# An attention stage with its value bias folded away, and its quantising and copying dealt out anew among VectorE, ScalarE and GpSimd

## The chip, the cores and the metric

The kernel runs on one core of a Trainium2 chip. The metric is the time of one execution on the device in microseconds, the median over several runs. The profile shows one execution of its own. TensorE's clock is given as the granted share of 2.4 GHz: 1.0 is 2.4 GHz and 0.5 is 1.2 GHz.

## The reference

It computes a small vision and text model for 32 images of 3 x 96 x 96 and 32 texts of 32 tokens. Each image gives 36 tokens (five shifted patch views, a product with a weight matrix, a layer norm over 192 features), each text 32 table rows; together 68 tokens of 192 features a batch element. Then come an attention with 12 heads of 16 features and a routed feed-forward with two banks of 128 matrices, each with a residual. What the change touches is the attention:

```
qkv = x @ qkv_w.T + qkv_b                     # x: 68 x 192 after a layer norm, per batch element
q, k, v = split into 12 heads of 16
true_scores = q @ k.T * 0.25
pred_scores = quantised(q) @ quantised(k).T    # each rounded down to a signed power of two
idx = the 32 largest pred_scores of each row
attn = softmax of true_scores at idx, 0 elsewhere
out = (attn @ v) @ proj_w.T + proj_b
```

Rows of attn add up to 1, so a bias b_v on v gives attn @ (v + b_v) = attn @ v + b_v, and after the projection the constant row b_v @ proj_w.T.

## The kernel before

The program is written out per engine, each with its own instruction stream; semaphores order them. After a start (embedding of the first images, constants, the router's embeddings) comes the attention loop. It has 34 slots, numbered b. Slots 0 to 3 and 24 to 33 are written out and 4 to 23 are a loop of four slots a turn. In slot b each engine works on several batch elements at once, in a fixed order:

- VectorE, `slot` under `block.vector`: `finish(b-3)` adds the residual into h1b (line 1302) once TensorE's projection is there. `add_bias_v(b-1)` adds the value bias to v out of PSUM (line 1276). Then `take8` four times on the predicted scores of b: 8 MAX8 (line 1288) and 8 MATCH_REPLACE8 (line 1294) each, which takes the 32 largest out of every row. Between the first two stands smax (line 1359), a row maximum of batch b-1, which waits for GpSimd. Between the second and the third stand a reciprocal, `quantise(b+1)` (lines 1263 and 1266), the scaled output o (1373) and the norm of b+2. In every second slot up to 27 it also takes the statistics of embedded patches.
- ScalarE: it copies the transposed probabilities of b-2 out of PSUM (pT, line 794, twice), the transposed norm of b+1 (xnT, 736), makes the gap from the taken scores of b-1 (807; it waits for VectorE's last step of the slot before), copies queries and keys with their bias (756), takes the exponential (814), copies oT (821), scales the norm (777) and copies both kinds of scores of b+1 (766, 769).
- GpSimd: the sum sc1 (617), `spread(b+1)`, which multiplies the queries by the head mask into block-diagonal form qbd (565, twice), sc2 = sc1 - smax (624), `rstd(b+2)`, the residual with the projection's bias hbp (557), and the last steps of the embedding in every second slot.
- TensorE: turns the probabilities (1001, twice, the second after the first pT copy) and the norm (957), queries and keys (965), attention (1011), values (976), a quarter of the embedding of four images (930, 934; up to slot 23), turns o (1020), the scores of b+1 (989: predicted ones in bf16 from eqbd and ek, true ones in fp32 from qbd and qk), the projection (1033).

The value bias and the projection's bias lie in `row_b` [128, 2, 192]. `quantise` works on raw bits: it takes the upper halves of fp32 words and masks them with 0xFF80. It makes ek from the keys, and eqbd from the spread queries qbd, 816 elements a partition.

After the attention come the routing and the two banks of expert matrices, which the change leaves alone.

Of the kernel before, what the change touches and what calls it, by code (L numbers as in the profile page):

```python
# [8 lines left out]
BF16 = mybir.dt.bfloat16  # L9
# [54 lines left out]
def build(nc, a_x, l_x, text_ids, w_shift_a, w_shift_l, w_mid_a, w_mid_l, tok_vec, tok_bias, vocab,  # L64
          w_qkv, qk_bias, row_vec, w_proj, f_know, r_know, w_route, route_bias, emb, out):
    ctx = ExitStack()
    with ctx:
# [43 lines left out]
        tok_row = sb("tok_row", [P, 2, D])  # L111
        tok_b = sb("tok_b", [HALF, 2])
        qkv = sb("qkv", [HALF, 2, 3 * D])
        qk_b = sb("qk_b", [HALF, 4])
        row_b = sb("row_b", [P, 2, D])
        wp = sb("wp", [HALF, 2, D])
        w_rt = sb("w_rt", [HALF, 2, P])
        rt_b = sb("rt_b", [P, 1])
# [21 lines left out]
        xn = sb("xn", [S, D])  # L140
        xnT = sb("xnT", [HALF, 2, 2, S])
        qk = sb("qk", [HALF, 2, 4, S])
        ek = sb("ek", [HALF, 2, S], BF16)
        qbd = sb("qbd", [HALF, 2, HH, S])
        eqbd = sb("eqbd", [HALF, 2, HH, S], BF16)
        v = sb("v", [S, 2, HEADS, HD + 1])
# [71 lines left out]
        for name in (  # L218
            "consts", "weights_in", "biases_in", "zeroed", "slots_zeroed", "ids_in", "text_in", "text_out",
            "c_memset", "c_select", "w_sum",  # L220
            "x_in", "emb_mm", "emb_turned", "emb_copied", "emb_bias", "emb_stat", "emb_aggr", "emb_rstd", "emb_eps", "ln_eps", "ln_eps2", "emb_norm", "emb_gamma", "emb_done", "emb_out",
            "hb_in0", "hb_in1", "hbr_in0", "hbr_in1", "ln_stat", "ln_aggr", "ln_rstd", "ln_done", "hbp_done", "xt_mm", "xt_copied", "qk_mm", "v_mm",
            "qk_copied", "qbd_done", "eqbd_done", "v_done", "score_mm", "score_copied",
            "topk", "dve_steps", "gap_done", "masked", "smax_done", "shifted", "exp_done", "srec_done", 
            "pt_mm", "pt_copied", "o_mm", "o_done", "ot_mm", "ot_copied", "proj_mm", "h1_done", "h1_out0", "h1_out1",
            "emb_steps", "emb_ss", "emb_root", "emb_scaled", "emb_flip", "emb_ready",
            *[f"t_in{d}" for d in range(DEPTH)], "t_stat", "t_aggr", "t_eps", "t_rstd", "t_shift", "t_norm", "t_turn", "t_xt", "t_qmm",
            "t_qd", "t_logit", "t_peak", "t_index", "t_marked", "t_exped", "t_hot", "t_seen", "t_pos", "t_placed",
            "t_weights", "fresh", "base_steps",
            "base_products", "tiles_known",  # L230
            "halves_cleared", "slot_steps0", "slot_steps1", "slots_known0", "slots_known1", "sent0", "sent1",
            *[f"got{d}" for d in range(DEPTH)], "sum_steps1", "sum_steps2", "summed1", "summed2",
            *[f"spread{d}" for d in range(DEPTH)], "r_in",
            "res_in0", "res_in1", *[f"out_done{d}" for d in range(DEPTH)], "pool_steps",
            *[f"{n}{d}" for d in range(DEPTH) for n in ("m_in", "h_in", "m_out", "m_over", "m_w")],
            *[f"{n}{r}" for r in range(2) for n in ("m_turn", "m_xt", "m_mm", "m_done")],
        ):
            S_(name)
# [272 lines left out]
        def _(pool):  # L511
# [40 lines left out]
            def residual(b, par):  # L552

                pool.wait_ge(sem[f"hbr_in{par}"], own16(b, par))
                if runs(b, 2, BATCH):
                    pool.wait_ge(sem["h1_done"], b - 1)
                nc.gpsimd.tensor_tensor(hbp[:, par, :], hbr[:, par, :], row_b[0:S, 1, :], ALU.add).then_inc(sem["hbp_done"], 1)

            def spread(b, par):

                pool.wait_ge(sem["qk_copied"], b + 1)
                if runs(b, 1, BATCH):
                    pool.wait_ge(sem["score_mm"], b)
                for g in range(2):
                    last = nc.gpsimd.tensor_tensor(
                        qbd[:, g], qk[:, par, g, :].unsqueeze(1).to_broadcast([HALF, HH, S]),
                        head_mask[:].unsqueeze(2).to_broadcast([HALF, HH, S]), ALU.mult)
                last.then_inc(sem["qbd_done"], 1)

            def embed_rstd(p):  # L570
                n = 2 * NPATCH
# [26 lines left out]

            pool.wait_ge(sem["emb_ss"], 1)
            nc.gpsimd.tensor_tensor(emb_m[:, 2:4], emb_m[:, 0:2], half_cols[:], ALU.pow).then_inc(sem["emb_root"], 1)  # L600
            pool.wait_ge(sem["biases_in"], 16 * 9)
            embed_rstd(0)
            embed_affine(0)
            rstd(0)
            spread(0, 0)
            embed_rstd(1)
            embed_affine(1)
            rstd(1)

            def slot(b, m):  # L610
# [9 lines left out]
                if runs(b, 1, BATCH):  # L620
                    pool.wait_ge(sem["smax_done"], b)
                    if runs(b, 2, BATCH):
                        pool.wait_ge(sem["exp_done"], b - 1)
                    nc.gpsimd.tensor_tensor(sc2[:], sc1[:, 1 - par], smax[:].unsqueeze(2).to_broadcast([ROWS, 8, S]),
                                            ALU.subtract).then_inc(sem["shifted"], 1)
                if runs(b, 0, BATCH - 3):
                    rstd(b + 2)
                if runs(b, 1, BATCH):
# [102 lines left out]
        def _(act):  # L731
# [16 lines left out]
            def embed_copy(p):  # L748
                act.wait_ge(sem["emb_turned"], p + 1)
                act.wait_ge(sem["emb_done"], p)  # L750
                nc.scalar.activation(tok[:], ps_vp[0:2 * NPATCH, D:2 * D], ACT.Copy).then_inc(sem["emb_copied"], 1)

            def copy_qk(b, par):
                act.wait_ge(sem["qk_mm"], b + 1)
                for o in range(4):
                    last = nc.scalar.activation(qk[:, par, o, :], ps_front[0:HALF, (2 + o) * S:(3 + o) * S],
                                                ACT.Identity, bias=qk_b[:, o:o + 1])
                last.then_inc(sem["qk_copied"], 1)
# [37 lines left out]
            def slot(b, m):  # L796
                par = m % 2
                front = runs(b, 0, BATCH - 2)
                attended = runs(b, 2, BATCH + 1)
                if attended:  # L800
                    copy_pt(b - 2, 0)
                if front:
# [116 lines left out]
        def _(pe):  # L919
# [60 lines left out]
            def scores(b, par):  # L980
# [3 lines left out]
                for bank2, lhs in ((ps_pred, eqbd), (ps_true, qbd)):  # L984
                    for g in range(2):
                        flat = lhs[:, g].rearrange("p h s -> p (h s)")
                        rhs = ek[:, g, :] if lhs is eqbd else qk[:, par, 2 + g, :]
                        for c in range(4):
                            last = nc.tensor.matmul(bank2[g][0:ROWS, c * S:(c + 1) * S], flat[:, c * ROWS:(c + 1) * ROWS],
                                                    rhs, start=True, stop=True)  # L990
# [48 lines left out]
                embed(0, k)  # L1039
            pe.wait_ge(sem["biases_in"], 16 * 9)  # L1040
            pe.wait_ge(sem["emb_scaled"], 1)
            nc.tensor.transpose(bank[5][:, 0:P], emb_s[:].rearrange("p r d -> p (r d)"), ident[:]).then_inc(sem["emb_flip"], 1)
            pe.wait_ge(sem["emb_ready"], 1)
            embed_turn(0, 0, 0)
            embed(1, 0)
# [187 lines left out]
        def _(dve):  # L1233
# [24 lines left out]
            def quantise(b, par):  # L1258

                dve.wait_ge(sem["qk_copied"], b + 1)  # L1260
                if runs(b, 1, BATCH):
                    dve.wait_ge(sem["score_mm"], b)
                nc.vector.tensor_scalar(ek[:].bitcast(U16), qk[:, par, 2:4, :].bitcast(U16)[:, :, 1::2], 0xFF80, None,
                                        ALU.bitwise_and)
                dve.wait_ge(sem["qbd_done"], b + 1)
                nc.vector.tensor_scalar(eqbd[:].rearrange("p g h s -> p (g h s)").bitcast(U16),
                                        qbd[:].rearrange("p g h s -> p (g h s)").bitcast(U16)[:, 1::2], 0xFF80, None,
                                        ALU.bitwise_and).then_inc(sem["eqbd_done"], 1)

            def add_bias_v(b, par):  # L1270

                dve.wait_ge(sem["v_mm"], b + 1)
                if runs(b, 2, BATCH):
                    dve.wait_ge(sem["o_mm"], b - 1)
                    dve.wait_ge(sem["proj_mm"], b - 1)
                nc.vector.tensor_tensor(v[:, par, :, 0:HD], ps_vp[0:S, 0:D].rearrange("p (h c) -> p h c", h=HEADS),
                                        row_b[0:S, 0, :].rearrange("p (h c) -> p h c", h=HEADS), ALU.add).then_inc(sem["v_done"], 1)

            def take8(b, par, r):

# [43 lines left out]
            nc.vector.reciprocal(emb_m[:, 6:8], emb_m[:, 4:6]).then_inc(sem["emb_steps"], 1)  # L1324
            dve.wait_ge(sem["emb_steps"], 3)
            for r in range(2):
                last = nc.vector.tensor_scalar(emb_s[:, r, :], emb_n[:, r, :], emb_m[:, 6 + r:7 + r], None, ALU.mult)
            last.then_inc(sem["emb_scaled"], 1)
            dve.wait_ge(sem["emb_flip"], 1)
            dve.wait_ge(sem["fresh"], 2)  # L1330
            nc.vector.tensor_copy(emb_t[0:DS, 0:NE], bank[5][0:DS, 0:P])
            nc.vector.tensor_copy(emb_t[DS:P, NE:2 * NE], bank[5][DS:P, 0:P]).then_inc(sem["emb_ready"], 1)

# [8 lines left out]
            def slot(b, m):  # L1342
# [5 lines left out]
                embeds = par == 1 and runs(b, 0, BATCH - 5)  # L1348
                if runs(b, 3, BATCH + 1):
                    finish(b - 3, 1 - par)  # L1350
                if back:
                    add_bias_v(b - 1, 1 - par)
                if take:
                    dve.wait_ge(sem["score_copied"], b + 1)
                    plain()
# [248 lines left out]
def lay_out(x, x_txt, L0_tok_W, L0_tok_b, L0_tok_gamma, L0_tok_beta, L0_txt_weight, L0_attn_qkv_w,  # L1604
# [14 lines left out]
    for s, (ra, ca) in enumerate([(2, 2), (2, 0), (0, 2), (0, 0)]):  # L1619
# [9 lines left out]
        "a_x": a_x, "l_x": l_x, "text_ids": x_txt.astype(np.int32).reshape(8, P).T,  # L1629
        "w_shift_a": w_shift_a, "w_shift_l": w_shift_l, "w_mid_a": w_mid_a, "w_mid_l": w_mid_l,  # L1630
        "tok_vec": rows(L0_tok_gamma, L0_tok_beta), "tok_bias": L0_tok_b.reshape(2, HALF).T, "vocab": L0_txt_weight,
        "w_qkv": split(L0_attn_qkv_w.T), "qk_bias": L0_attn_qkv_b[:2 * D].reshape(4, HALF).T,
        "row_vec": rows(L0_attn_qkv_b[2 * D:], L0_attn_proj_b), "w_proj": split(L0_attn_proj_w.T),
        "f_know": L0_ffn_f_know.reshape(NE, HALF, 2 * R).transpose(1, 0, 2), "r_know": L0_ffn_r_know.transpose(1, 0, 2),
        "w_route": split(np.concatenate([L0_ffn_W_fk, L0_ffn_W_rk], axis=1)),
        "route_bias": np.concatenate([L0_ffn_b_fk, L0_ffn_b_rk])[:, None],
# [20 lines left out]
```

## Time and profile before

| | us |
|---|---|
| time, median of 3 runs | 1201.36 |
| lowest and highest | 1199.05, 1204.85 |
| the profiled execution's own time | 1202.39 |
| its span, first to last instruction | 1200.7 |
| TensorE matmul busy | 797.4 (66%) |
| VectorE busy | 761.0 (63%) |
| GpSimd busy | 556.5 (46%) |
| ScalarE busy | 331.1 (28%) |
| mean granted clock over the span | 0.732 |

Shares over the whole span mix stages with different limits. The attention loop lies between some 55 and 530 us.

### The profile page before, as it was taken

To read this page: it belongs to the slowest core of one execution; us is meant where nothing else is said; L and a number is where in the kernel's file an instruction comes from. 1 tells how busy PE (TensorE), PEld (TensorE's weight loads), DVE (VectorE), ACT (ScalarE), POOL (GpSimd) and SP (SyncE) were. 2 spreads that over 40 slices of the span, in tenths; PEclk is the share of its full clock that TensorE was granted. 3 is DMA by queue.
4 is the path that set the end of the run, shared out by engine and by line. 5 is a ranking of instruction groups with operands and counts; after the bars stand their busy time and mean duration, and the time that the engine had idled before them with its cause. 6 is when DMAs were issued, how large, how long until landed. Compare 5 with 4: busy or idle time off the path is not lost.

```text
span 1200.7 us, 23743 instructions
## 1 busy us (share of the span) xinstructions
PE 797.4 (66%) x5829; PEld 701.6 (58%) x5829; DVE 761.0 (63%) x4775; ACT 331.1 (28%) x1042; POOL 556.5 (46%) x795
## 2 busy tenths in 40 slices
PE   4789989899989899866620038987800176759900
PEld 4788879788989888644410038987800043735900
DVE  1299999999999999924479115554534166535423
ACT  0233434343333333324410013333300032225400
POOL 3244444444444444225647741111067757774075
PEclk9778888887787755555555569999955577879955
DMA  6112433323232222010022249999893256569633
GB/s 197 33 34 101 151 112 118 114 101 111 90 111 90 91 92 91 8 29 24 10 80 79 78 142 317 332 338 293 273 394 127 94 187 205 180 193 349 200 112 95
DMA packets 83544, 173.48 MB, mean 144 GB/s; under 512 B 13840, under 2 KB 46800, under 8 KB 83312
## 3 DMA queue, kind: packets, MB, share of 16 engines
q1 hardware_dynamic: 54144, 97.91, 24.8%
q0 software_dynamic: 15184, 42.36, 11.0%
q10 hardware_dynamic: 14112, 32.12, 7.4%
q8 instruction: 29, 0.48, 0.2%
q14 instruction: 75, 0.61, 0.2%
HBM read 91.50 MB, written 80.84 MB: 144 GB/s over the span
## 4 chain that ended last, share of the span: by engine, by line
DVE 30%; PE 24%; POOL 21%; issue 16%; DMA 6%; ACT 1%; SPq 1%; DVEq 1%; POOLq 0%; ACTq 0%
DVE work L1294 14%; DVE top L1288 9%; POOL early L689 8%; PE bank L1168 6%; POOL slots_g L696 5%; POOL slots_x L681 5%; PE bank L1160 3%; PE bank L1200 2%; PE bank L1202 2%; DMA early<-in_f_know 2%; PE bank L1104 1%; PE bank L1191 1%; PE bank L930 1%; PE bank L1011 1%; PE bank L1088 1%
## 5 line engine op out<-in xcount | busy, mean ns | idle before, releaser
L1294 DVE MATCH_REPLACE8 work<-top,work 102x68 f32<-102x68 f32 x1024 | 204.4, 210 | 0.0
L1526 DVE COPY m_xT<-bank 96x256 f32<-96x256 f32 x196 | 82.3, 420 | 121.3 <-PE bank L1160 119.3
L1160 PE MATMUL bank<-ident,early 128*96 128x128 f32 x392 | 78.3, 282 | 114.9 <-DMA early<-slots_x 95.4
L1288 DVE MAX8 top<-work 102x8 f32<-102x68 f32 x1024 | 145.3, 212 | 4.2 <-ACT tru L769 2.9
L1160 PEld LDWEIGHTS bank<-ident,early 128*96 128x96 f32 x392 | 54.8, 170 | 119.3 <-issue 113.6
L1168 PE MATMUL bank<-early,m_xT 96*128 96x128 f32 x784 | 121.5, 279 | 0.0
L908 ACT ACTIVATE m_y<-bank 128x192 f32<-128x192 f32 x196 | 63.1, 330 | 207.1 <-PE bank L1202 167.3
L930 PE MATMUL bank<-xa,early 128*96 128x144 f32 x512 | 108.6, 370 | 17.3 <-DVE early L1312 16.3
L1191 PE MATMUL bank<-ident,m_h 128*128 128x128 f32 x196 | 45.3, 319 | 100.8 <-DMA m_h<-slots_g 100.4
L886 ACT ACTIVATE m_y<-bank 128x128 f32<-128x128 f32 x196 | 53.3, 277 | 207.8 <-PE bank L1168 203.6
L930 PEld LDWEIGHTS bank<-xa,early 128*96 128x96 f32 x512 | 98.9, 218 | 18.7 <-issue 16.3
L1543 DVE COPY m_xT<-bank 128x128 f32<-128x128 f32 x196 | 46.8, 286 | 94.2 <-PE bank L1191 92.9
L1168 PEld LDWEIGHTS bank<-early,m_xT 96*128 96x128 f32 x784 | 104.7, 194 | 0.2 <-DVE m_xT L1526 0.2
L1191 PEld LDWEIGHTS bank<-ident,m_h 128*128 128x128 f32 x196 | 24.0, 154 | 123.9 <-issue 105.8
L689 POOL DMA_INDIRECT early<-slots_y,s_all x68 | 65.0, 956 | 65.7 <-DMA slots_y<-m_y 39.2
L617 POOL TENSOR_TENSOR sc<-work,tru 102x544 f32<-102x544 f32 x32 | 42.6, 1333 | 92.4 <-ACT work L807 92.2
L1011 PE MATMUL bank<-v,pT 68*68 68x17 f32 x768 | 76.7, 252 | 12.1 <-ACT pT L794 12.1
L703 POOL DMA_DIRECT2D early<-slots_x x49 | 26.4, 539 | 124.5 <-PE bank L1160 122.9
L689 POOL DMA_INDIRECT early<-slots_h,s_all x68 | 65.2, 959 | 39.6 <-issue 20.4
L1011 PEld LDWEIGHTS bank<-v,pT 68*68 68x68 f32 x768 | 74.9, 198 | 14.6 <-ACT pT L794 14.6
L696 POOL DMA_INDIRECT slots_g<-g_sum,s_all x68 | 67.1, 987 | 34.8 <-issue 32.8
L681 POOL DMA_INDIRECT slots_x<-xn_all,s_all x68 | 65.7, 966 | 32.4 <-issue 19.8
(182 smaller groups left out, 1816.6 us busy)
## 6 DMA issues: line engine op xcount, KB each, us to landing
slots_x<-zero SPq DMA_DIRECT2D x28, 672.0 KB, 3.5
early<-slots_x POOLq DMA_DIRECT2D x49, 384.0 KB, 6.9
slots_y<-m_y ACTq DMA_DIRECT2D x49, 384.0 KB
slots_h<-m_y ACTq DMA_DIRECT2D x49, 256.0 KB
m_h<-slots_g SPq DMA_DIRECT2D x49, 256.0 KB, 4.2
early<-in_f_know SPq DMA_DIRECT2D x32, 384.0 KB, 6.7
r_all<-in_r_know SPq DMA_DIRECT2D x16, 768.0 KB, 17.0
slots_g<-zero SPq DMA_DIRECT2D x28, 240.0 KB, 4.4
```

The costliest lines, as they stand in the source:

```text
L681: nc.gpsimd.indirect_dma_start(slots_x, bass.IndirectOffsetOnAxis(s_all[:, 0, i, k:k + 1], 0), xn_all[:, i, :], None).then_inc(sem[f"sent{ ...
L689: nc.gpsimd.indirect_dma_start(g_in[:, i % DEPTH, k, 0:width], None, src, bass.IndirectOffsetOnAxis(s_all[:, r - 1, i, k:k + 1], 0)).then_ ...
L696: nc.gpsimd.indirect_dma_start(slots_g[part_of(i)], bass.IndirectOffsetOnAxis(s_all[:, 1, i, k:k + 1], 0), g_sum[:, i % DEPTH, 0:R], None) ...
L908: nc.scalar.activation(m_y[:, d, t, :], bank[2 + t][:, 0:D], ACT.Copy).then_inc(sem["m_done1"], 1)
L930: nc.tensor.matmul(half, wa[:, 4 * a + c, e * HALF:(e + 1) * HALF], xa[:, :, a:a + 2 * GRID - 1:2, c:c + 2 * GRID - 1:2], start=(a == 0 an ...
L1011: last = nc.tensor.matmul(ps_pt[0:S, head * (HD + 1):(head + 1) * (HD + 1)], pT[:, g, h * S:(h + 1) * S], v[:, par, head, :], start=True, ...
L1160: last = nc.tensor.transpose(turn_bank[t][0:HALF, c * P:(c + 1) * P], m_x[:, d, t, c:D:2], ident[:])
L1168: last = nc.tensor.matmul(bank[2 + t][:, 0:R], m_xT[0:HALF, t, c * P:(c + 1) * P], m_w[0:HALF, d, t, c * R:(c + 1) * R], start=(c == 0), s ...
L1191: nc.tensor.transpose(turn_bank[t][:, 0:P], m_h[:, d, t, :], ident[:]).then_inc(sem["m_turn1"], 1)
L1288: last = nc.vector.max(top8[:, c, :], work[:, par, c, :])
L1294: last = nc.vector.match_replace(work[:, par, c, :], top8[:, c, :], work[:, par, c, :], TAKEN)
L1526: nc.vector.tensor_copy(m_xT[0:HALF, t, :], turn_bank[t][0:HALF, 0:2 * P]).then_inc(sem["m_xt0"], 1)
```

## The change

The value bias no longer enters v. It is loaded beside the query and key biases (`qk_b`, now six columns), spread over 68 columns (vb), multiplied by the projection's weights on TensorE once at the start, and added to the projection's bias row. ScalarE copies v out of PSUM, at the head of its slot. VectorE quantises queries and keys in one instruction before they are spread, and GpSimd spreads the quantised queries as well. The order in GpSimd's slot is sum, spread, sc2, `spread_quantised`, rstd.

```diff
-        qk_b = sb("qk_b", [HALF, 4])
-        row_b = sb("row_b", [P, 2, D])
+        qk_b = sb("qk_b", [HALF, 6])
+        vb = sb("vb", [HALF, 2, S])
+        row_b = sb("row_b", [P, D])
-        ek = sb("ek", [HALF, 2, S], BF16)
+        eqk = sb("eqk", [HALF, 4, S], BF16)
 # GpSimd
+            def spread_quantised(b):
+
+                pool.wait_ge(sem["eqk_done"], b + 1)
+                for g in range(2):
+                    last = nc.gpsimd.tensor_tensor(
+                        eqbd[:, g], eqk[:, g, :].unsqueeze(1).to_broadcast([HALF, HH, S]),
+                        head_mask[:].unsqueeze(2).to_broadcast([HALF, HH, S]), ALU.mult)
+                last.then_inc(sem["eqbd_done"], 1)
-            pool.wait_ge(sem["biases_in"], 16 * 9)
+            pool.wait_ge(sem["bias_folded"], 1)
             spread(0, 0)
+            spread_quantised(0)
+                if runs(b, 0, BATCH - 2):
+                    spread_quantised(b + 1)
                 if runs(b, 0, BATCH - 3):
                     rstd(b + 2)
 # ScalarE
+            def copy_v(b, par):
+
+                act.wait_ge(sem["v_mm"], b + 1)
+                if runs(b, 2, BATCH):
+                    act.wait_ge(sem["o_mm"], b - 1)
+                    act.wait_ge(sem["h1_done"], b - 1)
+                nc.scalar.activation(v[:, par, :, 0:HD], ps_vp[0:S, 0:D].rearrange("p (h c) -> p h c", h=HEADS),
+                                     ACT.Copy).then_inc(sem["v_done"], 1)
+                if runs(b, 1, BATCH):
+                    copy_v(b - 1, 1 - par)
                 if attended:
                     copy_pt(b - 2, 0)
 # TensorE
-                        rhs = ek[:, g, :] if lhs is eqbd else qk[:, par, 2 + g, :]
+                        rhs = eqk[:, 2 + g, :] if lhs is eqbd else qk[:, par, 2 + g, :]
-            nc.tensor.transpose(bank[5][:, 0:P], emb_s[:].rearrange("p r d -> p (r d)"), ident[:]).then_inc(sem["emb_flip"], 1)
+            nc.tensor.transpose(bank[5][:, 0:P], emb_s[:].rearrange("p r d -> p (r d)"), ident[:])
+            for c in range(2):
+                last = nc.tensor.matmul(bank[5][0:S, D:2 * D], vb[:, c, :], wp[:, c, :], start=(c == 0), stop=(c == 1))
+            last.then_inc(sem["emb_flip"], 1)
 # VectorE
-                nc.vector.tensor_scalar(ek[:].bitcast(U16), qk[:, par, 2:4, :].bitcast(U16)[:, :, 1::2], 0xFF80, None,
-                                        ALU.bitwise_and)
-                dve.wait_ge(sem["qbd_done"], b + 1)
-                nc.vector.tensor_scalar(eqbd[:].rearrange("p g h s -> p (g h s)").bitcast(U16),
-                                        qbd[:].rearrange("p g h s -> p (g h s)").bitcast(U16)[:, 1::2], 0xFF80, None,
-                                        ALU.bitwise_and).then_inc(sem["eqbd_done"], 1)
-            def add_bias_v(b, par): ...
+                nc.vector.tensor_scalar(eqk[:].bitcast(U16), qk[:, par].bitcast(U16)[:, :, 1::2], 0xFF80, None,
+                                        ALU.bitwise_and).then_inc(sem["eqk_done"], 1)
+            nc.vector.tensor_copy(vb[:], qk_b[:, 4:6].unsqueeze(2).to_broadcast([HALF, 2, S])).then_inc(sem["emb_scaled"], 1)
+            nc.vector.tensor_tensor(row_b[0:S, :], row_b[0:S, :], bank[5][0:S, D:2 * D], ALU.add).then_inc(sem["bias_folded"], 1)
             nc.vector.tensor_copy(emb_t[0:DS, 0:NE], bank[5][0:DS, 0:P])
-                if back:
-                    add_bias_v(b - 1, 1 - par)
```

## Rows read from the trace of the kernel before

**Rows 1.** The profile's page, its head:

```profile
span 1200.7 us, 23743 instructions
```

**Rows 2.** Busy time by stretch: slots 4-24, 25-30, 17, 18; columns as headed.

```profile
core 0: us, PE busy (x) PEld busy (x) DVE busy (x) ACT busy (x) POOL busy (x), PEclk, DMA share, GB/s
111.15:411.32 300.17, 272.67 (x2268) 259.02 (x2268) 286.26 (x2236) 114.47 (x335) 139.33 (x231) 0.81 0.30 109
411.32:497.56 86.24, 79.81 (x504) 71.81 (x505) 84.21 (x635) 32.82 (x92) 36.75 (x58) 0.51 0.20 71
297.18:311.65 14.47, 13.96 (x99) 13.11 (x97) 14.09 (x110) 4.93 (x15) 6.42 (x11) 0.65 0.10 38
311.65:325.11 13.46, 13.04 (x106) 12.65 (x107) 13.26 (x106) 4.55 (x14) 6.83 (x11) 0.75 0.46 170
```

**Rows 3.** Waits, 200 to 440 us: total, times, longest.

```profile
DVE h1b L1302 <- issue: 5.4, 3, 2.0
```

**Rows 4.** Order of time, ScalarE and TensorE, slots 17-19: start, length, what.

```profile
295.42 0.53 ACT L794 ACTIVATE pT<-bank 68x408 f32<-68x408 f32 x1
...
310.11 0.82 PE L1033 MATMUL bank<-wp,oT 96*68 96x192 f32 x4
...
311.50 0.52 ACT L794 ACTIVATE pT<-bank 68x408 f32<-68x408 f32 x1
...
324.16 0.82 PE L1033 MATMUL bank<-wp,oT 96*68 96x192 f32 x4
...
325.54 0.52 ACT L794 ACTIVATE pT<-bank 68x408 f32<-68x408 f32 x1
...
335.56 0.82 PE L1033 MATMUL bank<-wp,oT 96*68 96x192 f32 x4
```

**Rows 5.** Order of time, VectorE, ScalarE and GpSimd at the head of slot 18.

```profile
311.65 0.34 DVE L1302 TENSOR_TENSOR h1b<-bank,hbp 68x192 f32<-68x192 f32 x1
...
311.89 0.30 ACT L736 ACTIVATE xnT<-bank 96x136 f32<-96x136 f32 x1
311.91 0.34 DVE L1276 TENSOR_TENSOR v<-bank,row_b 68x192 f32<-68x192 f32 x1
...
312.05 0.77 ACT L807 ACTIVATE work<-work,gap_col 102x544 f32<-102x544 f32 x1
...
313.11 1.33 POOL L617 TENSOR_TENSOR sc<-work,tru 102x544 f32<-102x544 f32 x1
...
314.81 0.71 DVE L1359 TENSOR_REDUCE smax<-sc 102x8 f32<-102x544 f32 x1
```

**Rows 6.** Groups by shape, 200 to 440 us: busy us, mean ns, idle before.

```profile
L557 POOL TENSOR_TENSOR hbp<-hbr,row_b 68x192 f32<-68x192 f32 x17 | 10.0, 586 | 0.0
...
L1266 DVE TENSOR_SCALAR eqbd<-qbd 96x816 uint16<-96x816 uint16 x17 | 9.6, 567 | 0.0
...
L1263 DVE TENSOR_SCALAR ek<-qk 96x136 uint16<-96x136 uint16 x17 | 3.1, 183 | 0.0
```

**Rows 7.** Order of time, slot 29, by engine: ScalarE, TensorE, GpSimd, VectorE.

```profile
468.62 0.51 ACT L794 ACTIVATE pT<-bank 68x408 f32<-68x408 f32 x1 [0.65 <-PE bank L1001]
...
472.38 2.84 PE L1011 MATMUL bank<-v,pT 68*68 68x17 f32 x24
...
477.52 0.87 PE L989 MATMUL bank<-ek,eqbd 96*102 96x68 bf16 x8
...
481.01 1.49 PE L1033 MATMUL bank<-wp,oT 96*68 96x192 f32 x4
...
473.62 1.69 POOL L565 TENSOR_TENSOR qbd<-qk,head_mask 96x408 f32<-96x408 f32 x2 [2.28 <-ACT qk L756]
475.28 1.09 POOL L624 TENSOR_TENSOR sc<-sc,smax 102x544 f32<-102x544 f32 x1
...
475.40 1.05 DVE L1263 TENSOR_SCALAR ek<-qk 96x136 uint16<-96x136 uint16 x1
```

**Rows 8.** Order of time at the start of the kernel.

```profile
32.56 0.29 DVE L1332 COPY emb_t<-bank 64x128 f32<-64x128 f32 x1
...
34.31 0.33 PE L946 MATMUL bank<-ident,tokT 96*72 96x96 f32 x2 [2.08 <-ACT tokT L744]
```

More of the change, by code:

```diff
@@ L222, in build @@
             "hb_in0", "hb_in1", "hbr_in0", "hbr_in1", "ln_stat", "ln_aggr", "ln_rstd", "ln_done", "hbp_done", "xt_mm", "xt_copied", "qk_mm", "v_mm",
-            "qk_copied", "qbd_done", "eqbd_done", "v_done", "score_mm", "score_copied",
+            "qk_copied", "eqk_done", "eqbd_done", "bias_folded", "v_done", "score_mm", "score_copied",
             "topk", "dve_steps", "gap_done", "masked", "smax_done", "shifted", "exp_done", "srec_done",
@@ L556, in residual @@
                     pool.wait_ge(sem["h1_done"], b - 1)
-                nc.gpsimd.tensor_tensor(hbp[:, par, :], hbr[:, par, :], row_b[0:S, 1, :], ALU.add).then_inc(sem["hbp_done"], 1)
+                nc.gpsimd.tensor_tensor(hbp[:, par, :], hbr[:, par, :], row_b[0:S, :], ALU.add).then_inc(sem["hbp_done"], 1)
             def spread(b, par):
@@ L564, in spread @@
                 for g in range(2):
-                    last = nc.gpsimd.tensor_tensor(
+                    nc.gpsimd.tensor_tensor(
                         qbd[:, g], qk[:, par, g, :].unsqueeze(1).to_broadcast([HALF, HH, S]),
                         head_mask[:].unsqueeze(2).to_broadcast([HALF, HH, S]), ALU.mult)
-                last.then_inc(sem["qbd_done"], 1)
+            def spread_quantised(b):
[5 more added lines that the diff above has]
+                last.then_inc(sem["eqbd_done"], 1)
             def embed_rstd(p):
@@ L1262, in quantise @@
                     dve.wait_ge(sem["score_mm"], b)
-                nc.vector.tensor_scalar(ek[:].bitcast(U16), qk[:, par, 2:4, :].bitcast(U16)[:, :, 1::2], 0xFF80, None,
-                                        ALU.bitwise_and)
-                dve.wait_ge(sem["qbd_done"], b + 1)
-                nc.vector.tensor_scalar(eqbd[:].rearrange("p g h s -> p (g h s)").bitcast(U16),
-                                        qbd[:].rearrange("p g h s -> p (g h s)").bitcast(U16)[:, 1::2], 0xFF80, None,
-                                        ALU.bitwise_and).then_inc(sem["eqbd_done"], 1)
[L1270 to L1277, printed above, removed]
+                nc.vector.tensor_scalar(eqk[:].bitcast(U16), qk[:, par].bitcast(U16)[:, :, 1::2], 0xFF80, None,
+                                        ALU.bitwise_and).then_inc(sem["eqk_done"], 1)
             def take8(b, par, r):
@@ L1326, in _ @@
             for r in range(2):
-                last = nc.vector.tensor_scalar(emb_s[:, r, :], emb_n[:, r, :], emb_m[:, 6 + r:7 + r], None, ALU.mult)
-            last.then_inc(sem["emb_scaled"], 1)
+                nc.vector.tensor_scalar(emb_s[:, r, :], emb_n[:, r, :], emb_m[:, 6 + r:7 + r], None, ALU.mult)
+            nc.vector.tensor_copy(vb[:], qk_b[:, 4:6].unsqueeze(2).to_broadcast([HALF, 2, S])).then_inc(sem["emb_scaled"], 1)
             dve.wait_ge(sem["emb_flip"], 1)
             dve.wait_ge(sem["fresh"], 2)
+            nc.vector.tensor_tensor(row_b[0:S, :], row_b[0:S, :], bank[5][0:S, D:2 * D], ALU.add).then_inc(sem["bias_folded"], 1)
             nc.vector.tensor_copy(emb_t[0:DS, 0:NE], bank[5][0:DS, 0:P])
@@ L1631, in lay_out @@
         "tok_vec": rows(L0_tok_gamma, L0_tok_beta), "tok_bias": L0_tok_b.reshape(2, HALF).T, "vocab": L0_txt_weight,
-        "w_qkv": split(L0_attn_qkv_w.T), "qk_bias": L0_attn_qkv_b[:2 * D].reshape(4, HALF).T,
-        "row_vec": rows(L0_attn_qkv_b[2 * D:], L0_attn_proj_b), "w_proj": split(L0_attn_proj_w.T),
+        "w_qkv": split(L0_attn_qkv_w.T), "qk_bias": L0_attn_qkv_b.reshape(6, HALF).T,
+        "row_vec": np.broadcast_to(L0_attn_proj_b, (P, D)), "w_proj": split(L0_attn_proj_w.T),
         "f_know": L0_ffn_f_know.reshape(NE, HALF, 2 * R).transpose(1, 0, 2), "r_know": L0_ffn_r_know.transpose(1, 0, 2),
```

## The prediction

> **What bounds the kernel now.** I read the page first, then the busy time by stretch, the groups of instructions by shape, and the order of time of single slots on ScalarE, VectorE, GpSimd and TensorE. The span is 1200.7 us [rows 1]; the change touches only the attention stage and its start, so the rest of it is taken as it is. I number the slots of the attention loop by the kernel's b and let a slot begin where VectorE adds the residual (h1b, line 1302). Slots 4 to 24 last 300.17 us together and slots 25 to 30 86.24 us. VectorE is busy 286.26 and 84.21 us of them, and TensorE 272.67 and 79.81 us, at mean granted clocks of 0.81 and 0.51 [rows 2]. So both are near full, and the reader must ask of each slot which of two loops closes last.
>
> The first loop is VectorE's own work: 13.46 us in an even slot (18) and 14.47 us in an odd one (17), which has the embedding's norm too [rows 2]. About every fourth slot VectorE sits idle ahead of h1b for "issue": 5.4 us in three times, and they are the slots at which its written loop turns round [rows 3]. I take 1.75 us each and leave it as it is.
>
> The second is the chain from ScalarE's first copy of the probabilities (pT, line 794) through TensorE's turns, products and scores to the projection (line 1033), which h1b then needs. In order of time it took 295.42 to 310.93 = 15.5 us in slot 17, 311.50 to 324.98 = 13.5 us in slot 18, and 325.54 to 336.38 = 10.8 us in slot 19 [rows 4]. The work is nearly the same; what differs is how long of each the clock is at 1.2 and how long at 2.4 GHz (0.65 in slot 17, 0.75 in slot 18, [rows 2]). Over slots 4 to 24 the chain, with its waits taken off, is of the first size 4 times, of the middle one (13.7 on average) 10 times, and 10.7 to 11.9 us 7 times. Its mean is 13.1 us, under VectorE's 14.3. It fits although some chains are longer than a slot because it may run ahead: slot 17's pT copy began 1.8 us before that slot's h1b (295.42 against 311.65 - 14.47 = 297.18 [rows 2, 4, 5]).
>
> **The change, part by part.** *VectorE.* It loses the bias add to v, which holds it from 311.91 and, like h1b at 311.65, for 0.26 us until the next may start (0.34 us of its own [rows 5]). It loses the wide quantising of eqbd, 567 ns for 816 elements; it keeps the narrow one, now for 272 elements and not 136 (183 ns) [rows 6]. A line through the two is 0.565 ns an element, so eqk takes 0.26 us. Bounds are 0.18 and 0.57. Starts follow some 0.08 us before a row's end, so the gain is 0.27 + 0.49 - 0.08 = 0.68 us a slot: 31 slots, 21 us, if nothing else moved.
>
> *ScalarE.* copy_v is put first in its slot and waits for h1_done: b - 2 means the h1b that opens this very slot. Before, ScalarE could pass to the pT copy at once. Behind the waiting instruction stand, on ScalarE: pT, xnT, the gap step (line 807), the second pT. TensorE waits for both pT copies and for xnT, GpSimd for the gap step, VectorE for GpSimd's sum. From slot 18 [rows 4, 5]: h1b ends 0.34 after the slot's start; copy_v may begin at 0.40. It is a copy of 192 elements from PSUM; xnT (136) holds ScalarE 0.16 us until the next starts, pT (408) 0.39, so 0.21 by a line between, with 0.16 and 0.39 as the bounds. pT then starts at 0.61 or later, xnT at 1.00, the gap step at 1.16.
>
> Effect one, on VectorE: gap step end 1.93, GpSimd's sum from 2.03 for 1.33 us, so smax (line 1359) may start at 3.40. VectorE is there at 3.16 - 0.27 = 2.89 [rows 5]. A new wait of 0.5 us in each slot eats most of the 0.68. Before, slot 18's sum ended 0.37 us ahead of smax.
>
> Effect two, on the second loop: it can't run ahead any more. It goes from h1b to h1b: 0.61, the chain, 0.05 to the next h1b: chain + 0.66. For slots 4 to 24:
> 4 long ones: 15.4 + 0.66 = 16.06, against 14.5 before; 64.2 in all.
> 7 middle ones without a turn of the loop (six even, one odd): 13.7 + 0.66 = 14.35; 100.4.
> 3 middle ones with a turn: VectorE's 14.47 - 0.68 + 0.5 + 1.75 = 16.04; 48.1.
> 5 short even ones: 13.46 - 0.68 + 0.46 = 13.24; 66.2.
> 2 short odd ones, one with a turn: 14.3 and 16.6; 30.9.
> Sum 309.8 against 300.17: +9.7 us.
>
> *GpSimd.* Two more multiplies a slot, 408 bf16 elements each, are not in the trace. The nearest row is the same shape in f32, two in 1.69 us (line 565 [rows 7]). Bounds are 1.2 (two of the 586 ns that 192 elements take as hbp [rows 6]) and 2.2 us (two of 1.09 us for 544 elements, line 624 [rows 7]). I take 1.7. They stand after sc2 and ahead of rstd, which waits for VectorE's later norm anyway. In slots with embedding TensorE is in its embedding products meanwhile and nothing waits. In slots 25 to 30 that cover is gone.
>
> A wait comes with them. In slot 29 the ek quantising of 136 elements took 1.05 us and ended with GpSimd's sc2 (475.28 to 476.37), where its mean is 183 ns [rows 6, 7]: VectorE's quantising stood while a GpSimd instruction ran. *SBUF — State Buffer* of the Trainium skill, under "SBUF: two separate sides", has the rule: the two share a port pair that a two-port VectorE instruction and a GpSimd one take whole. By that rule, the trace agrees.
>
> Slot 29 carried through [rows 7], counted from its start (468.45: pT starts 0.17 after it). pT moves from 0.17 to 0.61, so all behind it moves by 0.44: attention from 4.37 (2.84 long) to 7.21, spread from 5.61, sc2 7.3 to 8.36. VectorE's eqk stands until 8.36 and ends at 8.5. GpSimd's new multiplies: 8.55 to 10.25. Scores start at 10.3 (9.07 before: 477.52). From there to the projection's end is 482.50 - 477.52 = 4.98, so the next h1b is at 15.33. Six such slots are 92.0 against 86.24: +5.7 us. The bounds of the multiplies are -3 and +3 us on this.
>
> *The start.* The fold puts a copy, four fp32 matmuls (0.82 us as in slot 18's line 1033 [rows 4]) and an add of 0.34 ahead of the last emb_t copy, which ends at 32.85. TensorE next waits for tokT until 34.31 [rows 8], so 1.16 us hide in 1.46; at the half clock (1.49, slot 29 [rows 7]) it would be 0.4 over. I take 0. Slots 0 to 3 mostly lack the wait for h1_done (it begins with batch 2): the gain stands, -2 us. *The end.* In slot 32 ScalarE's gap step waits for copy_v and a pT copy, and VectorE waits for its result: +1 us. The bigger bias load and the smaller row load are nothing beside transfers of hundreds of KB.
>
> Sum: 9.7 + 5.7 - 2 + 1 = +14.4 us on the profiled execution's 1202.39: 1216.8. That execution lies 1.0 above the median of 1201.36, so the forecast is 1216 us.
>
> **The rivals.**
> *VectorE alone decides.* Its busy share, 286.26 of 300.17, speaks for it; the order of ScalarE's queue and the 0.37 us of slack at smax speak against. It gives 1201.4 - 21 = 1180.
> *The loop is shorter than I add up.* If only copy_v's 0.2 us enters the second loop and VectorE's new wait falls away, the five groups become 4 x 15.6, 7 x 13.9, 47.6, 5 x 12.8 and 30.2: 301.5 for 300.17, and the late slots even out: 1203, no change. For it: tru's copies end after the projection in the long slots, so pT was behind them before, too.
> *The clock gives way.* Slower by another mechanism, on TensorE: with the lockstep it idles in each short slot, which it used to fill. From slot 25 on, with 6.4 us of idle in 86.24, the clock shown is 0.51 [rows 2]. If slots 4 to 24 all ran the chain of slot 17 (clock 0.65), each would be 16.06: 337, +37, in all 1243. It decides once the mean clock of slots 4 to 24 falls under 0.75. *TensorE: Matmul & The Clock Gate* of the Trainium skill, under "HAM oscillation — how this bites in real kernels", warns that repeated waits send a kernel back to the half clock; whether this one's idle is enough, no row tells.
> The other side is the first rival: a faster kernel needs the smax wait to stay under 0.2 us and the chains to fit.
>
> **How the numbers follow.** Lockstep as added up 0.58, clock 0.12, short loop 0.19, VectorE alone 0.11. Within 0.5% (1195.4 to 1207.4), about what a measurement tells from no change, fall the short loop and the low edge of my case; slower takes most of the first two. Faster 0.12, same 0.20, slower 0.68. The range leaves out VectorE alone and what lies beyond the clock's case: 1198 to 1243.
>
> **What would show it.** Right: h1b to the first pT copy is 0.6 us or more in every slot from 3 on; VectorE idles 0.4 to 0.6 us ahead of smax, released by GpSimd's sum; h1b waits for line 1033 in the long slots; slots 25 to 30 last about 15.3 us each, with TensorE's scores waiting for eqbd; VectorE busy falls by some 20 us. Wrong: slots 4 to 24 together under 303 us, or a smax with no wait. A clock under 0.75 in them would be the third rival.

## The result, and the profile after

The changed kernel takes 1232.66 us, the median of ten runs (1226.53 to 1238.70), the kernel before 1202.42 in the same runs. The ratio is 1.0249, with a 95% interval from 1.0213 to 1.0285: slower by 2.5%. The forecast was 1216 us, slower by 1.2%. The direction and the place were right; the size forecast was half of the measured one.

The profiled execution has a span of 1237.4 us and a time of 1239.12, 6.5 above the median, so what its slots and stretches show adds up to more than the 30 us between the medians. Busy time by stretch, of the same slots as in [rows 2] and with the same columns: slots 4 to 24, slots 25 to 30, slot 17, slot 18.

```profile
113.21:436.96 323.75, 287.71 (x2285) 275.39 (x2286) 285.06 (x2195) 119.82 (x355) 174.57 (x273) 0.77 0.28 101
436.96:530.23 93.27, 82.17 (x510) 72.76 (x509) 82.85 (x623) 35.12 (x102) 46.78 (x70) 0.51 0.17 64
315.01:331.72 16.71, 15.29 (x113) 14.64 (x111) 14.56 (x106) 6.29 (x20) 8.36 (x14) 0.69 0.22 87
331.72:345.12 13.40, 11.08 (x113) 10.42 (x110) 12.65 (x104) 6.06 (x18) 8.24 (x13) 1.00 0.40 150
```

Slots 4 to 24 grew by 23.6 us and slots 25 to 30 by 7.0. What lies ahead of slot 4 grew by 2.1 and what lies behind slot 30 by 4.1. The reader is to see in the last two rows that a slot at the half clock for most of its length (0.69) is now far longer, 16.71 us for 14.47 [rows 2], and that the next one, at the full clock, has TensorE idle for 2.3 of its 13.40 us.

The waits of the changed kernel between 200 and 440 us (total, times, longest), to be read beside [rows 3], where h1b waited for "issue" alone:

```profile
PE bank L1024 <- ACT pT L815: 26.5, 16, 2.7
...
ACT v L771 <- DVE h1b L1315: 9.2, 7, 1.7
DVE h1b L1315 <- PE bank L1056: 7.8, 10, 1.8
...
DVE smax L1371 <- POOL sc L627: 4.8, 10, 0.6
...
DVE h1b L1315 <- issue: 4.0, 2, 2.0
```

A ring is closed in them: ScalarE's copy of v waits for VectorE's h1b, TensorE for the pT copy behind it, and h1b for TensorE's projection. The copy of v is seen to wait in 7 of some 16 slots. The others follow a slot that TensorE ended, and ScalarE is then still at that slot's last score copies (tru) when h1b starts. The head of slot 18, in order of time, is such a case and answers to [rows 5]:

```profile
331.72 0.35 DVE L1315 TENSOR_TENSOR h1b<-bank,hbp 68x192 f32<-68x192 f32 x1 [0.36 <-PE bank L1056]
...
332.19 0.33 ACT L771 ACTIVATE v<-bank 68x192 f32<-68x192 f32 x1
...
332.42 0.50 ACT L815 ACTIVATE pT<-bank 68x408 f32<-68x408 f32 x1
332.62 1.21 DVE L1301 MAX8 top<-work 102x8 f32<-102x68 f32 x8 [0.54 <-ACT tru L790]
332.81 0.28 ACT L748 ACTIVATE xnT<-bank 96x136 f32<-96x136 f32 x1
...
332.97 0.75 ACT L830 ACTIVATE work<-work,gap_col 102x544 f32<-102x544 f32 x1
...
333.89 1.33 POOL L627 TENSOR_TENSOR sc<-work,tru 102x544 f32<-102x544 f32 x1 [1.10 <-ACT work L830]
...
335.32 0.71 DVE L1371 TENSOR_REDUCE smax<-sc 102x8 f32<-102x544 f32 x1
```

Counted from h1b, v starts at 0.47, pT at 0.70, xnT at 1.09, the gap step at 1.25, the sum at 2.17. Forecast were 0.40, 0.61, 1.00, 1.16 and 2.03. But smax, at 3.60, did not wait here for the sum: VectorE had lost 0.54 us before that, at its first MAX8, which waited for tru.

### The profile page after: what moved, and what is told of

Same layout as the page of the kernel before. It is cut to its first block, busy times and chain, and to the rows that moved or that the text cites. A ratio compares the mean times of both kernels' runs of the same rounds, so it can differ in the third digit from the quotient of the medians.

```text
span 1237.4 us, 23800 instructions
## 1 busy us (share of the span) xinstructions
PE 815.7 (66%) x5833; PEld 719.4 (58%) x5833; DVE 755.8 (61%) x4713; ACT 339.4 (27%) x1074; POOL 609.4 (49%) x859
## 3 DMA queue, kind: packets, MB, share of 16 engines
q0 software_dynamic: 15184, 42.36, 10.8%
## 4 chain that ended last, share of the span: by engine, by line
PE 37%; POOL 22%; DVE 16%; issue 14%; DMA 7%; ACT 4%; SPq 1%; DVEq 0%; ACTq 0%; POOLq 0%
POOL early L701 7%; PE bank L1194 6%; DVE work L1307 6%; POOL slots_x L693 5%; POOL slots_g L708 5%; DVE top L1301 4%; PE bank L953 4%; PE bank L1034 4%; PE bank L1186 4%; PE bank L988 3%; PE bank L1012 3%; PE bank L1226 2%; PE bank L1228 2%; PE bank L957 2%; PE bank L1130 1%
## 5 line engine op out<-in xcount | busy, mean ns | idle before, releaser
L1194 PE MATMUL bank<-early,m_xT 96*128 96x128 f32 x784 | 125.3, 285 | 0.0
L1194 PEld LDWEIGHTS bank<-early,m_xT 96*128 96x128 f32 x784 | 108.5, 201 | 0.3 <-DVE m_xT L1538 0.2
L1034 PE MATMUL bank<-v,pT 68*68 68x17 f32 x768 | 83.2, 262 | 1.8 <-ACT pT L815 1.8
L1034 PEld LDWEIGHTS bank<-v,pT 68*68 68x68 f32 x768 | 82.4, 215 | 2.9 <-ACT pT L815 2.9
```

The lines of the kernel that those rows point to most:

```text
L1034: last = nc.tensor.matmul(ps_pt[0:S, head * (HD + 1):(head + 1) * (HD + 1)], pT[:, g, h * S:(h + 1) * S], v[:, par, head, :], start=True, ...
L1194: last = nc.tensor.matmul(bank[2 + t][:, 0:R], m_xT[0:HALF, t, c * P:(c + 1) * P], m_w[0:HALF, d, t, c * R:(c + 1) * R], start=(c == 0), s ...
```

## The experiments

**One move.** Theory: the wait at the head of ScalarE's queue costs the time, by taking from pT the lead that it had. Rival: GpSimd's new multiplies and the port that it shares with VectorE cost it. The first experiment moves copy_v:

```diff
-                if runs(b, 1, BATCH):
-                    copy_v(b - 1, 1 - par)
                 if attended:
                     copy_pt(b - 2, 0)
...
                 if attended:
                     copy_pt(b - 2, 1)
+                if runs(b, 1, BATCH):
+                    copy_v(b - 1, 1 - par)
```

> The changed kernel with one move: ScalarE's copy_v stands behind the second pT copy and no longer at the head of its slot. Theory (the lockstep through the wait for h1_done at the head of ScalarE's queue costs the time): pT may run ahead again, the wait ahead of smax goes, and slots 4 to 24 fall from 323.75 us to 286 to 295; slots 25 to 30 stay above the old 86.2 (about 89.5: the spreading of eqbd has no cover there). In all 1188 to 1200, ratio to before 0.99 to 1.00. Rival (GpSimd's extra multiplies and the port they share with VectorE cost it): slots 4 to 24 stay above 315, in all over 1222.

Measured: 1196.26 us, ratio 0.9945 (0.9920 to 0.9971). Its slots 4 to 24 and 25 to 30, in the columns of [rows 2]:

```profile
109.47:402.15 292.68, 264.59 (x2275) 249.49 (x2273) 274.97 (x2195) 120.51 (x358) 174.67 (x273) 0.85 0.30 111
402.15:492.91 90.76, 79.59 (x504) 70.35 (x505) 81.86 (x623) 33.55 (x97) 46.79 (x70) 0.52 0.19 71
```

All of GpSimd's new work is still there (174.67 us busy, 139.33 in [rows 2]), and 31 us are gone from slots 4 to 24. The rival is out for these slots. pT runs ahead again, as at the head of slot 21:

```profile
348.44 0.53 ACT L815 ACTIVATE pT<-bank 68x408 f32<-68x408 f32 x1
...
349.01 0.34 DVE L1315 TENSOR_TENSOR h1b<-bank,hbp 68x192 f32<-68x192 f32 x1
```

Of what the change takes off VectorE, 21 times 0.68 us, about half shows: these slots are 7.5 us under the kernel before.

**Each part alone.** The second experiment keeps the fold and copy_v at the head, with ek and eqbd quantised as before (lines 1263 and 1266 of the kernel before). The third keeps `add_bias_v` and takes the new quantising.

```diff
 # second: against the changed kernel
-                nc.vector.tensor_scalar(eqk[:].bitcast(U16), ...).then_inc(sem["eqk_done"], 1)
+                nc.vector.tensor_scalar(ek[:].bitcast(U16), ...)
+                dve.wait_ge(sem["qbd_done"], b + 1)
+                nc.vector.tensor_scalar(eqbd..., qbd...).then_inc(sem["eqbd_done"], 1)
 # third: against the kernel before, the reverse of this, with spread_quantised on GpSimd
```

> One part alone: the folded bias and ScalarE's copy_v at the head, but ek and eqbd quantised by VectorE as before. Theory (lockstep): nearly all of the loss is here. Slots 4 to 24 315 to 325 us, slots 25 to 30 about 87.5 (chain 13.9 + 0.66 = 14.55 each), in all 1218 to 1230. Rival (GpSimd's multiplies): near 1200.

Measured: 1244.48 us, ratio 1.0334 (1.0283 to 1.0386), more than the theory had: slots 4 to 24 were 333.40 us at a clock of 0.76, slots 25 to 30 92.83. My sum missed here too, and by more, though GpSimd had nothing new to do.

> The other part alone: VectorE adds the value bias as before, but quantises once and GpSimd spreads. Theory (lockstep elsewhere): VectorE gains 0.41 us a slot where it is the limit, slots 4 to 24 292 to 297 us; slots 25 to 30 about 89.5 (+3); in all 1195 to 1202. Rival (GpSimd's multiplies): over 1215.

Measured: 1206.80 us, ratio 1.0039 (1.0007 to 1.0070). Slots 4 to 24 were 299.67 us, over the 292 to 297 expected, so the 0.41 us a slot hardly came through, and slots 25 to 30 were 90.99 (89.5 expected). The parts don't add up: by their ratios +40 and +5 us alone, +30 together.

**The wait without the copy, and the wait without the change.** Two kernels have only the bare wait at the head of ScalarE's slot: one is the first experiment, the other the kernel before.

```diff
+                if runs(b, 3, BATCH):
+                    act.wait_ge(sem["h1_done"], b - 2)
                 if attended:
                     copy_pt(b - 2, 0)
```

> The first experiment, with a bare wait for h1_done put at the head of ScalarE's slot from slot 3 on; copy_v itself stays behind the second pT copy. Theory (it is the wait that costs, as it takes away the running ahead of pT): slots 4 to 24 316 to 324 us, in all 1222 to 1234, all but a few us of the change's loss. Rival (it is the 0.2 us that copy_v holds ScalarE ahead of pT): near the first experiment, slots 4 to 24 under 298.

> The kernel before, untouched but for a bare wait for h1_done at the head of ScalarE's slot from slot 3 on. Theory (the wait alone makes the loss, whatever else changes): slots 4 to 24 320 to 335 us, slots 25 to 30 88 to 92, in all 1230 to 1245, ratio 1.02 to 1.035. Rival (it needs the copy or GpSimd's new load as well): under 1210.

Measured: 1227.63 us, ratio 1.0163 (1.0094 to 1.0232), and 1235.17 us, ratio 1.0273 (1.0214 to 1.0332). The first two rows are of the first of them, the others of the second; each time slots 4 to 24 and 25 to 30.

```profile
110.55:430.39 319.84, 276.60 (x2285) 264.65 (x2286) 283.26 (x2195) 120.26 (x355) 174.92 (x273) 0.81 0.28 103
430.39:522.35 91.96, 79.34 (x510) 70.28 (x509) 82.08 (x622) 35.08 (x102) 46.85 (x70) 0.53 0.17 64
```

```profile
111.81:434.88 323.07, 280.52 (x2288) 269.34 (x2288) 298.22 (x2236) 116.77 (x337) 139.82 (x231) 0.79 0.28 101
434.88:525.70 90.82, 81.08 (x504) 73.08 (x505) 86.50 (x636) 32.76 (x91) 36.83 (x58) 0.50 0.18 67
```

One wait that does no work, put into the kernel before, is enough for a loss as large as the change's: its slots 4 to 24 are as long as the changed kernel's to 0.7 us. Put into the first experiment it brings back 27.2 of the 31.1 us. So the wait is shown to be the cause in these slots. That the two lengths agree to 0.7 us is in part chance, as VectorE has 0.68 us more to do in each slot of the one and ScalarE a copy more ahead of pT in the other. In slots 25 to 30 the wait alone makes 4.6 of the 7.0 us, and so does the new quantising alone (90.99, +4.8); there, too, the parts don't add up.

**Why twice as much as I had added up?** Two guesses. One is an order that I had overlooked: in every fourth slot ScalarE copies the embedding (tokT) behind the scores, so that it stands ahead of the next slot's pT. The other is the granted clock: after a short chain TensorE idles until pT comes, and the next slot starts at the half clock. The experiments move tokT ahead of the score copies in the changed kernel, and fill TensorE's wait with 8, then 28, bf16 matmuls whose results are not used:

```diff
+                    pe.wait_ge(sem["score_copied"], b + 1)
+                    for k in range(8):    # 28 in the second
+                        nc.tensor.matmul(bank[0][:, 4 * S:4 * S + P], ones_b[:], upper_b[:], start=True, stop=True)
                 if attended:
                     turn_probs(b - 2, par, 1)
```

> The changed kernel with ScalarE's copy of the embedding with its bias (tokT, once in four slots) ahead of the score copies and not behind them. Theory (in the lockstep that copy stands ahead of the next slot's pT: it begins 1.15 us after h1b in slots 5, 9, 13, 17, 21 and 0.68 in the others, which my sum left out): pT at 0.7 in these too, slots 4 to 24 at 320 to 322 us, in all 1229 to 1232. Rival (hidden): no change from 323.75 and 1233.

Measured: 1234.64 us, ratio 1.0235 (1.0171 to 1.0300). In slot 5 pT now starts 0.70 us after h1b, and the slot itself is 14.34 us. Slots 4 to 24 fell by no more than 0.67 us, to 323.08: slots 10, 14 and 22, 13.4 before, became 15.9 to 16.0 instead. The order was overlooked, but mending it brings nothing that can be told: with the ring closed, what one slot saves the next gives back.

> The changed kernel with eight bf16 matmuls of 128 columns added on TensorE in each slot while it waits for the first pT copy; their results are not used. Theory (the part of the loss beyond my sum is the granted clock, which sank because TensorE stands idle at every slot's head): the mean clock of slots 4 to 24 rises from 0.77 to 0.81 or more, those slots fall from 323.75 to 310 to 318 us, in all 1218 to 1228. Rival (the idle at the head has nothing to do with the clock): clock 0.76 to 0.78 and a time equal to or above the changed kernel's 1233.

> The changed kernel with 28 idle-time bf16 matmuls a slot (eight in the fourth experiment), about what TensorE stands idle at the head of a slot after a short chain. Theory (in the lockstep a slot at the full clock ends early, TensorE idles, the clock falls, and the next slot is long; a filled gap holds the clock): slots 4 to 24 go towards VectorE's own length, 13.4, 14.8, 13.4 and 16.4 in turn, 304 to 312 us, with the half clock in under 60 us of them; in all 1205 to 1220. Rival (the long slots don't come from the idle gap): 318 us or more, or longer by what the fillers take.

Measured: 1226.29 us, ratio 1.0183 (1.0144 to 1.0222), and 1225.31, ratio 1.0191 (1.0110 to 1.0272). Slots 16, 17 and 18 with eight fillers, and slots 4 to 24 and 25 to 30 with 28:

```profile
292.49:308.14 15.65, 14.43 (x106) 14.02 (x107) 13.82 (x103) 5.04 (x15) 7.36 (x11) 0.67 0.34 117
308.14:322.97 14.83, 12.47 (x131) 11.44 (x128) 13.50 (x106) 6.77 (x21) 8.08 (x13) 1.00 0.26 101
322.97:338.73 15.76, 14.52 (x106) 14.10 (x107) 13.67 (x105) 5.02 (x15) 8.52 (x13) 0.68 0.40 151
```

```profile
111.13:424.32 313.19, 283.29 (x2863) 270.80 (x2864) 280.34 (x2195) 122.38 (x358) 174.59 (x273) 0.91 0.28 104
424.32:517.14 92.82, 74.02 (x661) 68.40 (x659) 81.03 (x624) 33.49 (x97) 46.84 (x70) 0.73 0.19 69
```

The first three rows show the seesaw: 0.67, then 1.00 with 2.4 us of idle TensorE, then 0.68. With eight fillers the clock of slots 4 to 24 rose from 0.77 to 0.84 and their length fell only to 322.14, short of what I expected. With 28 the clock was 0.91 and the length 313.19, 10.6 us less. So the chains at the half clock cost the changed kernel some 10 us, but even with one chain of 15 us left its slots 4 to 24 stay 3.4 us above the 309.8 of my sum. Nor does the mean clock set the length: with the bare wait in the first experiment it was 0.81, as in the kernel before, and the slots took 319.84 for 300.17; with tokT moved it was 0.80, and they took 323.08. This fits a closed ring, in which a slot that ends early can no longer lend its time to a long one, so that it counts which slots the half clock falls on; no run tests that by itself. In slots 25 to 30 the 28 fillers stand in the way (16.5 us in slot 28), 3.3 us more than with eight; that and the spread of the runs leave no gain over eight in the whole kernel.

**Which parts are worth keeping.** Four kernels have copy_v behind the second pT copy. One takes the old quantising throughout, one (the hybrid) from batch 26 on, where no embedding product covers GpSimd's multiplies.

```diff
+                if is_static(b) and b >= 26:
+                    nc.vector.tensor_scalar(eqk[:, 2:4].bitcast(U16), ...)
+                    dve.wait_ge(sem["qbd_done"], b + 1)
+                    nc.vector.tensor_scalar(eqbd..., qbd...).then_inc(sem["eqbd_done"], 1)
+                    return
```

> Folded bias and ScalarE's copy_v behind the second pT copy, with ek and eqbd quantised by VectorE as before. Theory (VectorE's load decides in slots 4 to 24 once pT may run ahead, and GpSimd's eqbd costs the late slots): VectorE is only 0.27 us a slot lighter than before, so slots 4 to 24 last 293 to 297 us, more than the 292.7 of the first experiment; slots 25 to 30 84.5 to 86.5 against its 90.8. In all 1190 to 1199. Rival (GpSimd's multiplies cost in slots 4 to 24 too): those slots under 291.

Measured: 1202.15 us, ratio 0.9974 (0.9943 to 1.0005); slots 4 to 24 298.96, slots 25 to 30 85.97. The second number is as expected. The first is longer than expected, and longer than the first experiment's 292.68 by 6.3: with pT running ahead, VectorE's load counts in slots 4 to 24.

> The first experiment (copy_v behind the second pT copy), with the old quantising on VectorE from batch 26 on, that is in the slots after the embedding's last products. Theory (eqbd on GpSimd costs only where TensorE has no embedding products to cover it): slots 4 to 24 as in the first experiment, 291 to 294 us, slots 25 to 30 85 to 87.5 against 90.8, in all 1188 to 1194, faster than both kernels. Rival (the late slots are long for another reason, the half clock): 90 us there and no gain on the first experiment.

Measured: 1197.40 us, ratio 0.9940 (0.9908 to 0.9972). Slots 25 to 30 fell to 86.94 as the theory had it; the whole can't be told from the first experiment's. Its slots 4 to 24 took 288.17 us, though their code is the first experiment's (292.68): two executions of the same slots can differ by 4.5 us, and smaller differences in that stretch show nothing by themselves. To it the next adds tokT's earlier place, and the last one also the eight fillers and twelve more ahead of o's turning in slots 26 to 30.

> All that helped together: copy_v behind the second pT copy, the old quantising from batch 26 on, tokT ahead of the score copies. Theory (with pT free to run ahead, VectorE's 12.7 and 13.7 us a slot are the limit): slots 4 to 24 285 to 290 us, in all 1186 to 1197, ratio 0.985 to 0.995. Rival (tokT's place is hidden again): the same as the hybrid, 1197.

> The kernel before this with eight idle-time matmuls at the head of each slot and twelve ahead of the turning of o in slots 26 to 30. Theory (the late slots are long because the clock stays at 1.2 GHz): slots 25 to 30 fall from 86.9 to 82 to 85 us, slots 4 to 24 gain little as VectorE limits them; in all 1182 to 1192. Rival (the fillers delay the chain as much as the clock gives back): no gain.

Measured: 1190.48 us, ratio 0.9898 (0.9835 to 0.9962), and 1184.20 us, ratio 0.9846 (0.9785 to 0.9907). The first can't be told from the hybrid, so tokT's place is not shown to help here either. Slots 4 to 24 and 25 to 30 of the last:

```profile
109.41:397.30 287.89, 257.05 (x2460) 241.95 (x2459) 272.67 (x2195) 121.92 (x358) 174.22 (x273) 0.93 0.31 113
397.30:479.67 82.37, 70.56 (x603) 66.29 (x602) 80.98 (x629) 33.59 (x95) 36.78 (x58) 0.70 0.21 78
```

The clock in slots 4 to 24 rises from the 0.87 of the kernel without fillers to 0.93 and gives nothing, 286.91 against 287.89, as VectorE is the limit there: h1b waits for nothing but the turn of the loop. In slots 25 to 30 it rises from 0.53 to 0.70 and they fall from 86.42 to 82.37. This kernel is 1.5% faster than the one before and some 48 us faster than the change.

## Why the prediction was right or wrong

**The mechanism** was right in the main. pT starts 0.67 us or more after h1b in every slot from 3 on, h1b waits for the projection in the long slots, and the bare wait in the kernel before makes a loss of this size alone. Two of its signs came out otherwise. smax waits for GpSimd's sum in 15 of the slots 4 to 24; in the six others VectorE loses 0.54 to 0.58 us at its first MAX8, waiting for tru, a wait that the sum did not have. And VectorE's busy time fell by 5.2 us, from 761.0 to 755.8, and not by some 20: eqk, which stood whenever it met a GpSimd instruction, took 14.3 us in slots 4 to 24 where the forecast had 21 times 0.26.

**The late slots** came out nearly as carried through. Slot 29 of the changed kernel, by engine, answers to [rows 7]:

```profile
499.29 0.35 DVE L1315 TENSOR_TENSOR h1b<-bank,hbp 68x192 f32<-68x192 f32 x1 [0.69 <-PE bank L1056]
...
503.74 2.84 PE L1034 MATMUL bank<-v,pT 68*68 68x17 f32 x24
...
506.64 1.09 POOL L634 TENSOR_TENSOR sc<-sc,smax 102x544 f32<-102x544 f32 x1
506.77 1.12 DVE L1289 TENSOR_SCALAR eqk<-qk 96x272 uint16<-96x272 uint16 x1
...
507.97 1.69 POOL L574 TENSOR_TENSOR eqbd<-eqk,head_mask 96x408 bf16<-96x408 bf16 x2 [0.24 <-DVE eqk L1289]
509.71 0.90 PE L1012 MATMUL bank<-eqk,eqbd 96*102 96x68 bf16 x8 [1.04 <-POOL eqbd L574]
```

From the slot's start, attention is at 4.45 (4.37 forecast), the multiplies at 8.68 (8.55), the scores at 10.42 (10.3), the next h1b at 15.47 (15.33). All six slots took 93.27, not 92.0: +7.0 for +5.7. The new multiplies took 1.69 us for the 1.7 taken.

**The step that failed** is the table of five groups for slots 4 to 24, 309.8 us against a measured 323.75. It took the chains of the old trace, waits off, and added 0.66 to each. Slot by slot, 14.4 us are missing in three places; the other nine slots came out 0.4 under their forecast.
- Slots 4, 8 and 12, one middle and two short: forecast 40.8, measured 47.5 (+6.7). Their chains became 15 us. Slots 18 and 22 went the other way, from 13.5 to 11.0. So the old trace does not tell which slots will run at the half clock; that changed with the pace at which TensorE was fed. Over slots 4 to 24 the chains of 14.5 us and more rose from 4 (waits off) to 11, and the time at the half clock from 116 to 147 us of them. I had this as a rival with a threshold of 0.75 for the mean clock; at a mean of 0.77 it was already at work, and should have been a term of the sum.
- Slots 7, 11, 15, 19 and 23: forecast 79.0, measured 84.2 (+5.2). VectorE's own length is wrong in the first four. smax started 3.61 to 3.81 us after h1b, not 3.40, and the turn of the loop cost 2.0 us in the first three, not 1.75. And eqk, taken at 0.26, had a mean of 0.64 us between 200 and 440 us: I had carried the wait behind GpSimd's sc2 through for slot 29 alone, and it stands in the embedding slots as well, since there too the spreading begins later. Slot 23, which makes 1.7 of the 5.2, belongs to the first place instead: its chain took 15.2 us for 10.8 before, and h1b waited for it:

```profile
421.75 0.82 PE L1056 MATMUL bank<-wp,oT 96*68 96x192 f32 x4
...
422.61 0.35 DVE L1315 TENSOR_TENSOR h1b<-bank,hbp 68x192 f32<-68x192 f32 x1 [0.90 <-PE bank L1056]
```

- Slots 9, 13, 17 and 21: forecast 64.2, measured 66.7 (+2.5). tokT stands ahead of pT, which starts at 1.15. My sum had passed over this line of ScalarE's order.

The three can't be mended one by one, as the experiment with tokT shows, so they are an account of the slots and no list of savings. How much of the 13.9 us is the clock's and how much VectorE's waits and stalls stays open: 28 fillers brought 10.6 us, but they raised the clock to 0.91, well above the 0.81 of the old trace.

**The start**: emb_t's last copy now ends 0.40 us before tokT, so the fold is hidden. That slot 4 began 2.1 us later is not the change's doing, as the turn of the router's embeddings began 3.1 us later (35.03, 31.96 before); in the first experiment, whose start is the same, it began at 31.62. From that turn to slot 4 it took 79.2 us before and 78.2 after: -1.0 for the forecast -2. **The end** moved by 4.1 us for the 1 forecast; in the twelve experiments that stretch lay between 700.3 and 709.6 us, so no part of it is told apart.

**The rivals.** VectorE alone is out for this change; once copy_v is moved its saving shows in part, 1196 against 1204 in the same runs where it would have given 1180. The short loop is out. The clock's case was partly at work, at a mean of 0.77 and so short of its own threshold. The range held the time; what was too narrow was the likeliest case, which had no spread for the clock.

## What to carry to other kernels

A wait at the head of an in-order queue costs what the queue had in hand, not the length of the instruction: look at how far ahead of the awaited event the instructions behind it used to start, here 1.8 us in a slot of 14, and put the waiting one behind those that others need first. Where two engines are both near full, lengths that vary from turn to turn are evened out only by running ahead; once a ring is closed, each turn costs the longer of the two. And when such a change makes TensorE wait, take its clock as part of the sum, slot by slot and not as a mean.

## What was not expected of the hardware

- TensorE's clock and the kernel's pace answered each other: in the changed kernel five slots of 13.4 us ran at 1.00 with TensorE idle for 2.3 us, and the slot after each at 0.68 to 0.79. Short bf16 matmuls in the idle stretches raised the mean from 0.77 to 0.91, and in slots 25 to 30 of the best kernel from 0.53 to 0.70.
- GpSimd's multiply with a broadcast operand took the same time for 408 elements of bf16 as of fp32, 866 and 865 ns in the mean.
- A VectorE tensor_scalar that met a GpSimd instruction stood until that one was done: eqk took from 0.23 to 1.18 us, with a median of 0.84.
